# Row maxima carried in eight contraction rows of the score matmuls, and turned by one matmul a step

## The diff under test

The negated maxima get eight contraction rows of their own, rows 96 to 103 of the stacks. In the key stack these rows hold a one in the head that the row belongs to and zeros elsewhere; in the query stack every head's columns hold the maxima of all eight heads. The key-major score matmul of a head so adds that head's maxima itself, with 104 contraction rows (116 in unit 0) in place of 96 (108), and the eight matmuls that added them are gone. To bring the maxima from one column per head into rows, a matmul against the identity turns them (121 x 8 to 8 x 121) into bank 0 once they are reduced; VectorE copies the result to SBUF and from there, repeated for the eight heads, into the query stack. In TensorE's queue the turn for the next step stands after this step's key-major scores and ahead of the context matmuls of the step before. The query-major scores of a step wait for the copy out of bank 0, the key-major ones for the repeated rows. GpSimd fills the keys' rows once at the start. In unit 0 the eight rows are also part of the query-major matmul, so the queries' rows are cleared ahead of it.

```diff
-STACK_R = STACK + len(PAIRS) * DR
+STACK_M = STACK + H
+STACK_R = STACK_M + len(PAIRS) * DR
...
-        def rows_of(unit):
+        def rows_of(unit, with_max):
-            return STACK_R if unit == 0 else STACK
+            return STACK_R if unit == 0 else STACK_M if with_max else STACK
...
             def score_max(q, unit, b, step):
-                par, mla, n = parity(unit), unit == 0, rows_of(unit)
+                par, mla, n = parity(unit), unit == 0, rows_of(unit, False)
...
+                        pe.wait_ge(rows_clear.sem, rows_clear.at(q, 1))
-                pe.wait_ge(max_done.sem, max_done.at(q, step))
+                pe.wait_ge(maxT_out.sem, maxT_out.at(q, step))
...
             def scores_by_key(q, unit, b, step):
-                par, mla, n = parity(unit), unit == 0, rows_of(unit)
+                par, mla, n = parity(unit), unit == 0, rows_of(unit, True)
                 pe.wait_ge(exp_done.sem, exp_done.at(q, step))
+                pe.wait_ge(max_rows.sem, max_rows.at(q, step + 1))
...
+                m.then_inc(b_done.sem, 1)
-            def subtract_max(q, unit, b, step):
+            def turn_max(q, unit, b, step):
                 pe.wait_ge(max_done.sem, max_done.at(q, step + 1))
-                for h in range(H):
-                    m = pe.matmul(psum[0:T, 2 + h // HG, (h % HG) * T:(h % HG + 1) * T],
-                                  neg_max[b % 2][0:T, h:h + 1].to_broadcast([T, T]), ident_b[0:T, 0:T],
-                                  start=False, stop=True, skip_group_check=True)
-                m.then_inc(b_done.sem, 1)
+                pe.matmul(psum[STACK:128, 0, 0:T], neg_max[b % 2][0:T, :], ident_b[0:T, 0:T], start=True, stop=True,
+                          skip_group_check=True).then_inc(maxT_done.sem, 1)
...
                 for i, (qq, unit, b, step) in enumerate(steps):
                     if i + 1 < len(steps):
                         score_max(*steps[i + 1])
                     scores_by_key(qq, unit, b, step)
-                    subtract_max(qq, unit, b, step)
                     if i == 1:
                         pe.wait_ge(w_done.sem, w_done.at(q, -1))
+                    if i + 1 < len(steps):
+                        turn_max(*steps[i + 1])
                     if i:
                         weigh(*steps[i - 1])
                     more(unit - 1 if unit else E, b)
...
             def row_max(q, unit, b, step):
                 dve.wait_ge(a_done.sem, a_done.at(q, step + 1))
-                dve.wait_ge(b_done.sem, b_done.at(q, step - 1))
+                dve.wait_ge(maxT_done.sem, maxT_done.at(q, step - 1))
...
+            def max_out(q, unit, b, step):
+                dve.wait_ge(maxT_done.sem, maxT_done.at(q, step + 1))
+                dve.wait_ge(max_rows.sem, max_rows.at(q, step - 1))
+                dve.tensor_copy(neg_max_t[b % 2][STACK:STACK_M, :], psum[STACK:STACK_M, 0, 0:T]).then_inc(maxT_out.sem, 1)
+                dve.wait_ge(maxT_out.sem, maxT_out.at(q, step + 1))
+                if unit == 0 and b == 0:
+                    dve.wait_ge(rows_clear.sem, rows_clear.at(q, 1))
+                rows = q_stack[parity(unit)][STACK:STACK_M, :].rearrange("p (h c) -> p h c", h=H)
+                dve.tensor_copy(rows[:, :, b * T:(b + 1) * T],
+                                neg_max_t[b % 2][STACK:STACK_M, :].rearrange("p (o t) -> p o t", o=1).to_broadcast(
+                                    [H, H, T])).then_inc(max_rows.sem, 1)
...
                 for i, (qq, unit, b, step) in enumerate(steps):
                     if 0 < i < len(steps) - 1:
                         row_max(*steps[i + 1])
+                    if i + 1 < len(steps):
+                        max_out(*steps[i + 1])
                     if i:
                         norm_ctx(*steps[i - 1])
                     more(unit - 1 if unit else E, b)
...
+            pool.wait_ge(mla_consts, 16 * len(MLA_CONSTS))
+            for i, stack in enumerate(k_stack):
+                pool.tensor_copy(stack[STACK:STACK_M, :].rearrange("p (h c) -> p h c", h=H),
+                                 ident[STACK:STACK_M, STACK:STACK_M].rearrange("p (h o) -> p h o", o=1).to_broadcast(
+                                     [H, H, C])).then_inc(unit_rows, 1)
+                pool.wait_ge(unit_rows, i + 1)
+            pool.memset(q_stack[0][STACK:STACK_M, :], 0.0).then_inc(rows_clear.sem, 1)
+            pool.wait_ge(rows_clear.sem, rows_clear.at(0, 1))
```

More of the change, by code:

```diff
@@ L148, in build_program @@
         ones = sb("ones", 3 * DH)
-        neg_max = [sb("neg_max0", H, BF16), sb("neg_max1", H, BF16)]
+        neg_max = [sb("neg_max0", HP, BF16), sb("neg_max1", HP, BF16)]
+        neg_max_t = [sb("neg_max_t0", T, BF16), sb("neg_max_t1", T, BF16)]
         h1T = sb("h1T", FC * C)
@@ L179, in build_program @@
         (conv_consts, mla_consts, expert_consts, ffn_consts, zeroed, setup_dve,
-         setup_pe, setup_rs, bias_done, half_done, half_sent) = (
+         setup_pe, setup_rs, bias_done, half_done, half_sent, unit_rows) = (
             ctx.enter_context(nc.semaphore(n))
             for n in ("conv_consts", "mla_consts", "expert_consts", "ffn_consts", "zeroed", "setup_dve", "setup_pe",
-                      "setup_rs", "bias_done", "half_done", "half_sent"))
+                      "setup_rs", "bias_done", "half_done", "half_sent", "unit_rows"))
         s_conv, s_relu, s_bnst = ([Signal(f"{n}{i}") for i in range(SETS)] for n in ("s_conv", "s_relu", "s_bnst"))
@@ L217, in build_program @@
         a_done, max_done, b_done, exp_done, av_done = signals("a_done max_done b_done exp_done av_done", STEPS)
+        maxT_done, maxT_out, max_rows = signals("maxT_done maxT_out max_rows", STEPS)
+        rows_clear = Signal("rows_clear")
         log_done, rec_done, norm_done = signals("log_done rec_done norm_done", STEPS // 2)
@@ L359, in stack_rotary @@
                             if pair[side] == part:
-                                sp.dma_start(stack[STACK + i:STACK_R:len(PAIRS), :],
+                                sp.dma_start(stack[STACK_M + i:STACK_R:len(PAIRS), :],
                                              r_part[part][side * HP:side * HP + ROPE, :]).then_inc(rotary_in.sem, 16)
@@ L449, in scores_by_key @@
             def scores_by_key(q, unit, b, step):
-                par, mla, n = parity(unit), unit == 0, rows_of(unit)
+                par, mla, n = parity(unit), unit == 0, rows_of(unit, True)
                 pe.wait_ge(exp_done.sem, exp_done.at(q, step))
+                pe.wait_ge(max_rows.sem, max_rows.at(q, step + 1))
                 for h in range(H):
-                    pe.matmul(psum[0:T, 2 + h // HG, (h % HG) * T:(h % HG + 1) * T], head(k_stack[par], h, b, n),
+                    m = pe.matmul(psum[0:T, 2 + h // HG, (h % HG) * T:(h % HG + 1) * T], head(k_stack[par], h, b, n),
                               head(q_stack[par], h, b, n), start=h % HG == 0, stop=True, skip_group_check=True)
@@ L457, in scores_by_key @@
                     for half in range(2):
-                        pe.matmul(psum[0:T, 2 + half, 0:C], ident_b[0:T, 0:T],
-                                  causal_b[0:T, T:2 * T].rearrange("p (o k) -> p o k", o=1).to_broadcast([T, HG, T]),
-                                  start=False, stop=True, skip_group_check=True)
-            def subtract_max(q, unit, b, step):
-                pe.wait_ge(max_done.sem, max_done.at(q, step + 1))
-                for h in range(H):
-                    m = pe.matmul(psum[0:T, 2 + h // HG, (h % HG) * T:(h % HG + 1) * T],
-                                  neg_max[b % 2][0:T, h:h + 1].to_broadcast([T, T]), ident_b[0:T, 0:T],
-                                  start=False, stop=True, skip_group_check=True)
-                m.then_inc(b_done.sem, 1)
+                        m = pe.matmul(psum[0:T, 2 + half, 0:C], ident_b[0:T, 0:T],
+                                      causal_b[0:T, T:2 * T].rearrange("p (o k) -> p o k", o=1).to_broadcast([T, HG, T]),
+                                      start=False, stop=True, skip_group_check=True)
+                m.then_inc(b_done.sem, 1)
+            def turn_max(q, unit, b, step):
+                pe.wait_ge(max_done.sem, max_done.at(q, step + 1))
+                pe.matmul(psum[STACK:128, 0, 0:T], neg_max[b % 2][0:T, :], ident_b[0:T, 0:T], start=True, stop=True,
+                          skip_group_check=True).then_inc(maxT_done.sem, 1)
             def weigh(q, unit, b, step):
@@ L601, in first @@
                 score_max(0, 0, 0, 0)
+                turn_max(0, 0, 0, 0)
                 for b in range(G):
+                    if b + 1 < G:
+                        score_max(0, 0, b + 1, b + 1)
                     if b == 0:
@@ L605, in first @@
                     scores_by_key(0, 0, b, b)
-                    if b + 1 < G:
-                        score_max(0, 0, b + 1, b + 1)
-                    subtract_max(0, 0, b, b)
                     if b:
                         weigh(0, 0, b - 1, b - 1)
```

(22 more changed lines are left out.)

## What the kernel has to compute

```python
q, k, v = split(x @ Wqkv.T + bqkv)                # 8 heads of 16
attn = softmax(einsum('bhqd,bhkd->bhqk', q * scale, k))
ctx = einsum('bhqk,bhkd->bhqd', attn, v)
x = layernorm(x + ctx @ Wo.T + bo)
h = gelu(gelu(x @ W1.T + bf1) @ W2.T + bf2)
out_e = layernorm(x + h)
```

## The kernel as it stood

| what | value |
|---|---|
| time, median of 3 | 966.78 us (965.8 to 971.01) |
| the profiled execution's own time | 958.22 us |
| its span, slowest core | 956.4 us (cores 949.9 to 956.4) |
| TensorE matmuls (PE) | 862.2 us busy, 90% |
| weight loads (PEld) | 608.6 us, 64% |
| VectorE (DVE) | 562.8 us, 59% |
| ScalarE (ACT) | 517.1 us, 54% |
| GpSimd (POOL) | 290.5 us, 30% |
| mean granted TensorE clock, that core | 0.955 |

### One profiled run, no edit

How to read it: one execution, slowest core, us unless ns; L and a number is a source line. 1 busy time by engine, 2 the same in 40 slices (tenths; PEclk the granted TensorE clock), 3 DMA queues, 4 the chain that set the end, 5 groups by cost and what they waited for, 6 DMA issues and landing times.

```text
span 956.4 us, 25087 instructions; the slowest of 8 cores (949.9 to 956.4 us)
## 1 busy us (share of the span) xinstructions
PE 862.2 (90%) x9992; PEld 608.6 (64%) x9992; DVE 562.8 (59%) x1625; ACT 517.1 (54%) x814; POOL 290.5 (30%) x355
## 2 busy tenths in 40 slices
PE   6976676999999999899999999999999998988896
PEld 2432555787786558787875467787855587777443
DVE  2443223766663677776645687767546767656256
ACT  2432135666645566666654666676465666654442
POOL 0002002454420244544311354545112443532011
PEclk9995577999999999999999999999999999999899
DMA  5793104424320033333400224242200424240000
GB/s 134 186 301 108 33 6 121 114 78 116 79 69 2 16 100 85 97 95 78 122 2 1 74 64 127 76 115 71 66 1 16 110 75 114 78 116 13 1 0 11
DMA packets 70795, 73.35 MB, mean 77 GB/s; under 512 B 8199, under 2 KB 67607, under 8 KB 70423
## 3 DMA queue, kind: packets, MB, share of 16 engines
q1 hardware_dynamic: 70391, 71.61, 28.4%
q10 hardware_dynamic: 288, 0.14, 0.1%
HBM read 16.45 MB, written 0.99 MB: 18 GB/s over the span
## 4 chain that ended last, share of the span: by engine, by line
PE 70%; DVE 10%; SPq 9%; issue 5%; ACT 3%; DMA 2%; POOL 1%; POOLq 0%; DVEq 0%; ACTq 0%
PE psum L732 11%; PE psum L783 10%; PE psum L487 8%; PE psum L515 6%; PE psum L404 6%; PE psum L439 6%; SPq L347 5%; PE psum L454 5%; PE psum L466 5%; DVE z_tok L1081 4%; PE psum L496 3%; SPq L360 3%; DVE neg_max L1092 2%; PE psum L528 2%; PE psum L562 2%
## 5 line engine op out<-in xcount | busy, mean ns | idle before, releaser
L821 ACT ACTIVATE probs<-psum 121x968 f32<-121x968 f32 x144 | 141.2, 981 | 145.6 <-PE psum L466 145.4
L1092 DVE TENSOR_REDUCE neg_max<-psum 121x8 bf16<-121x968 f32 x144 | 167.4, 1162 | 54.5 <-PE psum L439 33.4
L1390 POOL TENSOR_TENSOR rstd<-veps,minus_half 121x4 f32<-121x4 f32 x64 | 64.6, 1009 | 295.3 <-DVE veps L1076 295.3
L1004 ACT ACTIVATE h1T<-psum,ecols 128x484 f32<-128x484 f32 x128 | 84.1, 664 | 88.6 <-PE psum L732 84.2
L732 PE MATMUL psum<-x1T,w 128*128 128x484 f32 x256 | 125.4, 580 | 0.0
L783 PE MATMUL psum<-h1T,w 128*128 128x484 f32 x256 | 123.6, 569 | 0.0
L439 PEld LDWEIGHTS psum<-k_stack,q_stack 96*121 96x121 bf16 (+1 forms) x1152 | 83.3, 139 | 56.0 <-issue 26.6
L439 PE MATMUL psum<-k_stack,q_stack 96*121 96x121 bf16 (+1 forms) x1152 | 92.7, 225 | 27.2 <-DVE neg_max L1092 12.9
L454 PE MATMUL psum<-q_stack,k_stack 96*121 96x121 bf16 (+1 forms) x1152 | 90.1, 222 | 1.6 <-ACT probs L821 1.1
L487 PE MATMUL psum<-probs,v_one 121*32 121x121 f32 x2304 | 90.1, 274 | 0.9 <-issue 0.3
L466 PE MATMUL psum<-ident_b,neg_max 121*121 121x121 bf16 x1152 | 89.1, 221 | 0.4 <-DVE neg_max L1092 0.4
(11 more groups left out here) (141 smaller groups left out, 1340.9 us busy)
## 6 DMA issues: line engine op xcount, KB each, us to landing
q_stack<-q_part SPq DMA_DIRECT2D x216, 121.0 KB, 2.4
k_stack<-k_part SPq DMA_DIRECT2D x216, 121.0 KB, 2.4
x1T<-in_x SPq DMA_DIRECT2D x16, 468.8 KB, 4.8
w<-in_w SPq DMA_DIRECT2D x2, 2048.0 KB, 15.3
out<-acc SPq DMA_DIRECT2D x3, 242.0 KB
wo<-in_wo SPq DMA_DIRECT2D x1, 512.0 KB, 5.4
bo_rows<-in_bo_rows SPq DMA_DIRECT2D x1, 512.0 KB, 7.0
wq<-in_wq SPq DMA_DIRECT2D x1, 512.0 KB, 6.0
```

What stands on the lines that cost most here:

```text
L821: act.activation(probs[b % 2][0:T, :].rearrange("p (a c) -> p a c", a=2), psum[0:T, 2:4, 0:C], ACT.Exp, scale=MLA_SCALE if unit == 0 else ...
L1004: act.activation(h1T[:, c * C:(c + 1) * C], bank(c), ACT.Gelu, bias=ecol(f"bf1_{c}", e)).then_inc(gelu1_done.sem, 1)
L1092: dve.tensor_reduce(neg_max[b % 2][0:T, :].rearrange("p (a h) -> p a h", a=2), psum[0:T, 0:2, 0:C].rearrange("p a (h k) -> p a h k", h=HG) ...
L1390: pool.tensor_tensor(dst[0:T, 0:m], src[0:T, 0:m], minus_half[0:T, 0:m], ALU.pow).then_inc(rstd_sig.sem, 1)
```

## Forecast, written ahead of the run

The prediction took TensorE as the bound in the expert attention. It added 2.3 us for each of 36 units, +83 us, and perhaps some 5 us for the initial fill, giving 1055 us, range 1010 to 1105.

## On the chip

The edit cost 23.2% of the run time.

The changed kernel took 1192.74 us (four runs, 1190.52 to 1193.32) where the kernel before took 967.17 us: ratio 1.232, 95% interval 1.2281 to 1.2359. Executions in which one die ran at a lower clock than the other are left out of all times and ratios here. The kernel became slower by about 225 us, well above the range that was given. On its slowest core the profiled span grew from 956.4 to 1191.3 us and the mean granted TensorE clock fell from 0.955 to 0.850.

A forecast was written before the change was run, and what follows sets the result against it.

The forecast's parts named there:

- the direction: Whole kernel: slower by over 0.5%, given a chance of 0.93.
- the mechanism: TensorE's queue in each step: TensorE stands idle before the turn until the reduction ends, delaying the context matmuls.
- its size in one step: Context matmuls of a step: start 0.55 us later although less work is queued; +79 us over 144 steps.
- the sum over a unit: Four steps of an expert: 19.7 us instead of about 17.4, 2.3 us for each of 36 units, +83 us.
- The 17.4: Expert attention before the change: about 17.4 us taken for a unit's four steps.
- the 4.4 us a step: Expert attention before the change: 36 steps in a stretch of 160 us, about 4.4 us each.
- 65 us of TensorE's queue: Eight small matmuls a step removed from TensorE: about 65 us less queue over 144 steps.
- The price of the copies themselves: VectorE, each step: first copy about 0.2 us, the repeat over eight lanes between 0.35 and 1.1 us.
- GpSimd's fill: Start of the kernel: GpSimd's initial fill of the stacks may add some 5 us.

## Afterwards

### Why the prediction was wrong, and where it was right

**The main cause.** TensorE takes the matmuls in the order of its queue: in three successive steps of the changed kernel the context matmuls start 0.1 to 0.2 us after the turn that stands ahead of them, whether that waited 0.81, 1.68 or 2.40 us. Put in front of the context matmuls, the turn of the maxima makes them wait until VectorE has reduced the scores that were computed just before; this wait, together with the clock that falls because of it, is most of the loss from 967 to 1193 us. The kernel before with nothing but this wait added, all its matmuls kept and no copies, took 1.157 (1.152 to 1.162) of its time, out of the 1.232 of the whole change. The changed kernel with the turn moved behind the context matmuls took 1.103. In the changed kernel's trace TensorE is idle for 185.2 us in front of the turn.

**Right: the direction, the mechanism and its size in one step.** The prediction said that the context matmuls would start 0.55 us later in each step although less work is queued, as the reduction ends about 1 us after the key-major scores have left the queue. In an undelayed step it is 0.64 us (2.08 us from the first score matmul to the context matmuls, 1.44 before). In such a step the removed matmuls gave nothing back, because the end of the reduction, not the queue, set when the turn could start.

**Wrong: the sum over a unit.** The prediction went through the four steps of an expert and got 19.7 us instead of about 17.4, 2.3 us for each of 36 units, +83 us, and so 1055 us in all. The 17.4 was the mis-sized term: it goes with the 4.4 us a step that came from dividing a stretch of 160 us by its 36 steps, and that stretch held parts of the dense layers too. The starts of the key-major scores give an expert's four steps, before and after:

```profile
404.43 0.62 PE L454 MATMUL psum<-q_stack,k_stack 96*121 96x121 bf16 x8
408.57 0.61 PE L454 MATMUL psum<-q_stack,k_stack 96*121 96x121 bf16 x8
412.82 0.62 PE L454 MATMUL psum<-q_stack,k_stack 96*121 96x121 bf16 x8
415.84 0.61 PE L454 MATMUL psum<-q_stack,k_stack 96*121 96x121 bf16 x8
420.16 0.62 PE L454 MATMUL psum<-q_stack,k_stack 96*121 96x121 bf16 x8
```

```profile
486.70 0.62 PE L460 MATMUL psum<-q_stack,k_stack 104*121 104x121 bf16 x8
491.37 0.61 PE L460 MATMUL psum<-q_stack,k_stack 104*121 104x121 bf16 x8
496.27 0.62 PE L460 MATMUL psum<-q_stack,k_stack 104*121 104x121 bf16 x8
500.69 0.61 PE L460 MATMUL psum<-q_stack,k_stack 104*121 104x121 bf16 x8
507.18 0.62 PE L460 MATMUL psum<-q_stack,k_stack 104*121 104x121 bf16 x8
```

They took 4.14 + 4.25 + 3.02 + 4.32 = 15.7 us before, and 4.67 + 4.90 + 4.42 + 6.49 = 20.5 us after. That is 4.8 us a unit, twice the forecast. With 15.7 us for today's unit the prediction's own sum would have come to about 1116 us. The last two steps are where most of it goes. In the third the reduction stands behind the statistics of a layer norm and TensorE waits 1.68 us, where it did not wait before. In the last VectorE's standardization stands ahead of the reduction, itself behind a product that waits for the context matmuls by way of ScalarE's reciprocals. TensorE now waits 2.40 us in one piece, where it waited 0.73 and 0.44 us for the same work of VectorE before, and what follows runs at half clock.

That the time after, 19.7 us, was off by only 0.8 us is partly luck. From the context matmuls at 503.80 to the key-major scores at 507.18 it is 3.38 us at the lower clock; the same groups elsewhere in the trace hold the queue for 0.97 + 0.47 + 0.45 = 1.89 us at the full one. So some 1.5 of the 20.5 us are the clock, which the prediction did not have.

**Wrong by omission: the clock.** Every duration was taken at the clock of before. The mean granted clock of the slowest core fell from 0.955 to 0.850. Behind the wait of 2.40 us the sixteen context matmuls took 1.03 us instead of 0.62. In another step the eight rotary projections of the next latent attention took 2.86 + 3.43 us, where the kernel before took 1.81 + 1.81 us. In the last 13 steps of the second group the clock was 0.74, and they took 77.4 us instead of 48.2. That the clock is a real part of the loss was shown by running the key-major scores of the experts twice in the changed kernel, that is by adding 1024 matmuls of work that is not needed: the ratio fell from 1.232 to 1.191, some 40 us of the 960 us of before, with the clock at 0.914. Three passes gave 1.184. As the clock was still below that of before, the 40 us are a lower bound. An estimate of the whole comes from the busy time: TensorE was busy 63 us more, though eight matmuls a step gone (65 us) and a turn added (0.1 to 0.2 us each) should have made it busy some 40 us less, so some 100 us of busy time go with the lower clock. It also means that taking eight matmuls a step out, which was to save 65 us of TensorE's queue, made this order of work slower: in the wait that it brings, as many needless matmuls more than paid for themselves.

**The copies and the turn: a smaller part.** The kernel before with the wait alone took 1.157; the changed kernel with two passes of the expert scores, which has as many matmuls there plus the turn and the copies, took 1.191. The 3.4 points between them, some 33 us, are an estimate of what the new chain over VectorE adds. By the starts of the key-major scores, as means of the eight cores, 14 us of them lie in the steps themselves, 13 us in the three passages from the dense layers to the next group (71.6 us in place of 67.2) and 4.5 us ahead of the first group's steps. The prediction had not priced the passages: there the copy out of PSUM stands behind a normalization. The price of the copies themselves was near: 0.29 us (0.2 was said) and on average 0.50 us (0.35 to 1.1 was said). The second copy takes 0.41 us wherever GpSimd is idle beside it, and up to 0.73 us where it is not; the reduction takes 1.16 us for as many elements in each lane. The Trainium skill's page "VectorE: DVE Perf Modes", section "The perf-mode tier table (the rule you actually need)", puts a copy of 16-bit data within SBUF into the fastest tier, at four times the rate of a reduction. The trace agrees so far as 0.41 us is well under half of the reduction's 1.16 us.

**The start.** GpSimd's fill, priced at some 5 us, cost nothing that shows: it ended 1.57 us before the result of VectorE that GpSimd needed next. The first group's steps began 4.7 us later all the same (157.4 us against 152.7, means of the eight cores), for another reason: the very first key-major scores now wait for a reduction, a turn and the copies, and begin 5.48 us after the first query-major ones where it was 1.66 us. That the figure fits is luck.

**What stays open.** With the turn behind the context matmuls the kernel was still at 1.103. Its trace shows 79.8 us of waiting at the turn and 23.9 us for the copy at the next scores, and a clock of 0.886. How this splits between VectorE's order of work, the copies and the clock was not separated. A place for the turn behind the projections was not tried, nor one for the reduction ahead of the statistics and the standardization in VectorE's queue.

### What to carry to other kernels

Before an instruction that depends on another engine is put into an in-order queue, subtract the end of what stands ahead of it from the end of what it waits for: the difference is idle time for everything behind it, and taking matmuls out of that gap saves nothing. Size the step from the distance between two starts of the same instruction inside the loop, not from a stretch divided by a count. And where a change makes TensorE wait in every step, price its work at the lower clock as well.

### What the runs showed of the hardware

More work made the kernel faster: 1024 needless matmuls of 121 columns took the ratio from 1.232 to 1.191 and the granted clock of the slowest core from 0.850 to 0.914. In the changed kernel the clock was at half speed (0.50, 1.2 GHz, against 1.00, 2.4 GHz) for the context matmuls that followed a wait of 2.40 us, while those that followed 0.81 and 1.68 us in the two steps ahead ran at full speed. The fall can also come while TensorE is at work: in another step, behind a wait of 1.68 us, the context matmuls still took 0.62 us, and the rotary projections right after them slowed down. In the kernel before the clock stayed at 1.00 over the whole stretch of 134 us, with TensorE busy for 128 us of it. The eight contraction rows more cost nothing in the matmul itself: eight score matmuls took 0.61 us with 104 rows as with 96.
